# Clearing the unused expert rows with long scatters, and copying other weight chunks to bf16 at other times

**Profile.** The page is one execution under the profiler, slowest core; times in us unless marked ns, Lnnn a source line. Parts: engine busy times, 40 slices in busy tenths (PEclk is TensorE's granted clock), DMA queues, the critical chain, the costliest instruction groups (busy, mean ns, idle before and its releaser), DMA issues.

```text
span 2340.5 us, 44278 instructions; the slowest of 8 cores (2311.5 to 2340.5 us)
## 1 busy us (share of the span) xinstructions
PE 2202.0 (94%) x15652; PEld 1392.1 (59%) x15660; DVE 1065.1 (46%) x2179; ACT 693.6 (30%) x1342; POOL 390.1 (17%) x626
## 2 busy tenths in 40 slices
PE   5899999999999999999899798799989999999997
PEld 4666654556555664566444357387686686775433
DVE  5677775577656765565541131111211212211466
ACT  3454551455425552444221101121211212211000
POOL 1111110121102210121113511011111011011220
PEclk9999999999999999999999899899999999999998
DMA  7999976887779988798796789999999989999998
GB/s 127 181 185 197 178 151 183 229 226 187 151 207 227 195 176 188 220 235 194 166 240 166 200 244 142 187 203 220 230 225 213 194 182 213 204 209 198 253 310 296
DMA packets 122798, 475.95 MB, mean 203 GB/s; under 512 B 17856, under 2 KB 17872, under 8 KB 111568
## 3 DMA queue, kind: packets, MB, share of 16 engines
q0 software_dynamic: 88880, 306.28, 67.5%
q1 hardware_dynamic: 33696, 166.74, 21.0%
HBM read 534.85 MB, written 156.76 MB: 295 GB/s over the span
## 4 chain that ended last, share of the span: by engine, by line
PE 73%; DMA 14%; DVE 7%; issue 4%; another core or an unknown queue 1%; ACT 0%; DVEq 0%; POOL 0%; SPq 0%; ACTq 0%; POOLq 0%
PE ps L799 14%; PE ps L756 14%; PE ps L467 10%; PE ps L767 9%; PE ps L441 7%; PE ps L480 7%; PE ps L452 6%; DMA out<-acc 2%; DVE FW L1151 2%; DMA wr<-wb 2%; PE ps L692 1%; DMA out<-y 1%; DMA wv<-wv_t 1%; DMA y1d<-y 1%; DMA xp<-x_own 1%
## 5 line engine op out<-in xcount | busy, mean ns | idle before, releaser
L799 PE MATMUL ps<-wr,gb 128*128 128x512 bf16 x1120 | 246.6, 383 | 30.4 <-DMA wr<-wb 28.5
L467 PE MATMUL ps<-wv,xT 128*128 128x256 bf16 x2048 | 239.5, 276 | 18.2 <-DVE qt L1216 7.5
L1091 ACT ACTIVATE sil<-ps 128x256 bf16<-128x256 f32 (+2 forms) x160 | 74.9, 470 | 585.2 <-PE ps L756 433.8
L452 PE MATMUL ps<-xT,wq 128*128 128x512 bf16 x1024 | 241.8, 379 | 3.6 <-DVE qt L1216 3.0
L756 PE MATMUL ps<-xg,wr 128*128 128x256 bf16 x2048 | 244.5, 273 | 0.6 <-ACT eos L1111 0.6
L767 PE MATMUL ps<-xg,wr 128*128 128x0 bf16 x2048 | 244.9, 273 | 0.0
L480 PE MATMUL ps<-wo,ob 128*128 128x512 bf16 x1024 | 228.5, 381 | 11.5 <-DVE y L1348 9.3
L441 PE MATMUL ps<-xT,wk 128*128 128x512 bf16 x1024 | 231.4, 379 | 1.7 <-DMA wk<-wkb 1.3
L1497 DVE TENSOR_TENSOR gb<-sil,ps 128x256 bf16<-128x256 bf16 (+1 forms) x128 | 62.4, 488 | 371.4 <-PE ps L756 286.8
L467 PEld LDWEIGHTS ps<-wv,xT 128*128 128x128 bf16 x2048 | 199.3, 99 | 46.0 <-issue 20.6
L1697 POOL DMA_DIRECT2D wr<-w_t x190 | 102.7, 551 | 725.9 <-PE ps L767 280.3
(11 more groups left out here) (174 smaller groups left out, 2641.2 us busy)
## 6 DMA issues: line engine op xcount, KB each, us to landing
wr<-w_t POOLq DMA_DIRECT2D x190, 512.0 KB, 28.6
wr<-wb POOLq DMA_DIRECT2D x50, 512.0 KB, 29.8
wb<-w_t POOLq DMA_DIRECT2D x45, 512.0 KB, 38.6
wv<-wvb POOLq DMA_DIRECT2D x42, 512.0 KB, 6.5
wk<-wkb POOLq DMA_DIRECT2D x40, 512.0 KB, 12.3
wq<-wqb POOLq DMA_DIRECT2D x40, 512.0 KB, 9.1
y1d<-y SPq DMA_DIRECT2D x20, 1024.0 KB, 9.0
xst<-xs SPq DMA_DIRECT2D x40, 512.0 KB
```

The source lines that it names most:

```text
L452: ins = t.matmul(self.ps[:, b, :], self.wq[i % 2][:, k * 128:(k + 1) * 128], self.xT[q % 2][:, k, :], start=(k == 0), stop=(k == 15))
L467: ins = t.matmul(self.ps[:, b, (i % 2) * 256:(i % 2 + 1) * 256], self.x_of(q)[:, k, i * 128:(i + 1) * 128], self.wv[:, k * 256:(k + 1) * 2 ...
L799: ins = t.matmul(self.ps[:, bk, :], lhs, self.wr[c % NRING][:, dg * 512:(dg + 1) * 512], start=(ic == 0), stop=(ic == 7))
L1091: a.activation(self.sil[n % 2][:, 0:w], self.ps[:, self.bank[0, b, ic, s], 0:w], AF.Silu).then_inc(self.a_sil, 1)
```

**Old kernel.**

| what | value |
|---|---|
| time, median of 3 runs | 2361.64 us (2358.62 to 2661.96) |
| the profiled execution's own time | 2342.07 us |
| its span on the slowest core | 2340.5 us (cores: 2311.5 to 2340.5 us) |
| TensorE matmul busy | 2202.0 us, 94% |
| VectorE busy | 1065.1 us, 46% |
| ScalarE busy | 693.6 us, 30% |
| GpSimd busy | 390.1 us, 17% |
| chain that ended last | TensorE 73%, DMA 14%, VectorE 7%, issue 4% |
| bytes moved by the core's DMA engines | 475.95 MB, mean 203 GB/s |
| granted TensorE clock by core | 0.979 to 0.985 |

**Task.**

```python
x = x + attention(layernorm(x), Wq, Wk, Wv, Wo, norm_w)          # x: (4, 4096, 2048)
xf = layernorm(x).reshape(-1, 2048)
weights, idx = jax.lax.top_k(softmax(xf @ gate_w.T), 2)
h = einsum('td,eid->eti', xf, w1)                                # e: 8 experts, i: 1024
g = silu(h) * einsum('td,eid->eti', xf, w3)
eo = einsum('eti,edi->etd', g, w2)
y = einsum('etd,te->td', eo, comb)                               # comb: weights at idx
z = silu(xf @ ws1.T) * (xf @ ws3.T) @ ws2.T                      # the shared expert
out = x + (y + z).reshape(shape)
```

**Patch.** The 40 scatters of one row per index become eight scatters (one per expert) that write runs of five rows, 20 KB per index, from a zeroed buffer of 5 x 2048, then a wait for these eight, then one scatter of single rows for the up to four empty rows of each expert that no whole run covers. The nine are issued together ahead of chunk 25, where before there were groups of five ahead of chunks 27 to 34. VectorE clears the buffer in the second step of block 0 and works out the indices in the third (before: in the fifth); SyncE waits for the last scatter before its first read of slots.

Of the shared expert's 24 chunks now 16 (j = 8 to 23) are copied, before 5; of each expert's 4, before 5; together 48, before 45. No copy is left in the expert part: ten are added in groups 32 to 46 (three at 32, then one every second group) and one in group 77. A chunk that comes from a copy waits for all copies.

```diff
--- before.py
+++ after.py
@@ -51,10 +51,10 @@
             YN[_b, _t, _d] = _y
 NRING = 18
 
-CASTS = [(_e, _j) for _e in (8, 0, 1, 2, 3, 4, 5, 6, 7) for _j in (3, 8, 13, 18, 23)]
+CASTS = [(8, _j) for _j in range(8, 24)] + [(_e, _j) for _e in range(NX) for _j in (5, 11, 17, 23)]
 CAST_OF = {_ej: _n for _n, _ej in enumerate(CASTS)}
-LATE_CASTS = 8
-CAST_AT = {_g: (5 if _g in (48, 64) else 1) for _g in range(48, 77)}
+CAST_AT = {_g: 5 if _g in (48, 64) else 1 for _g in range(48, 78)}
+CAST_AT.update({_g: 3 if _g == 32 else 1 for _g in range(32, 47, 2)})
 
 NACC = 10
 ABUF = [0, 1, 2, 3, 4, 0, 1, 2] + [3, 4, 0, 1, 2, 5] + [3, 4, 0, 1, 2, 5] + [6, 7, 8, 9]
@@ -217,16 +217,23 @@
...
+        self.zero = at("zero", [128, 5 * D], BF16, 32768)
...
@@ -1307,22 +1313,30 @@
             v.tensor_scalar(self.wide[:, :], self.r8[:, :], float(CAP - 256), None, OP.min)
             v.reduce_max(self.flag[:, 0:1], self.cnt[:, :], axis=AX.X).then_inc(self.v_flag, 1)
 
-    def dve_empty(self, v):
-
-        v.wait_ge(self.d_sc[2], 32 * 5)
-        v.memset(self.xn2[2][:, :], 0.0).then_inc(self.v_zero, 1)
-        v.wait_ge(self.p_iota, 4)
-        cb = self.cnt[:, :]
-        cnt = bass.AP(tensor=cb.tensor, offset=cb.offset, ap=[list(cb.ap[0]), [1, NX], [0, 5]])
-        v.tensor_tensor(self.zrow[:, :, :], self.zbase[:, :, :], cnt, OP.add).then_inc(self.v_tmp, 1)
+    def dve_then(self, v, ins):
+        ins.then_inc(self.v_tmp, 1)
         self.nv_tmp += 1
         v.wait_ge(self.v_tmp, self.nv_tmp)
-        v.tensor_tensor(self.zend[:, :, :], self.zrow[:, :, :], self.zend[:, :, :],
-                        OP.is_ge).then_inc(self.v_tmp, 1)
-        self.nv_tmp += 1
-        v.wait_ge(self.v_tmp, self.nv_tmp)
-        v.scalar_tensor_tensor(self.zidx[:, :, :], self.zend[:, :, :], FAR, self.zrow[:, :, :], OP.mult,
-                               OP.add).then_inc(self.v_zero, 1)
+
+    def dve_empty(self, v):
+
+        v.wait_ge(self.p_iota, 6)
+        self.dve_then(v, v.tensor_scalar(self.zc[:, :], self.cnt[:, :], float(CAP), None, OP.min))
+        v.tensor_tensor(self.zo[:, :], self.zp[:, :], self.zc[:, :], OP.is_lt)
+        v.tensor_scalar(self.zm[:, :], self.zw[:, :], 5.0, None, OP.is_lt)
+        self.dve_then(v, v.tensor_tensor(self.zs[:, :], self.zw[:, :], self.zc[:, :], OP.add))
+        v.scalar_tensor_tensor(self.zidx[:, 0:NX], self.zo[:, :], FAR, self.zb[:, :], OP.mult, OP.add)
+        self.dve_then(v, v.scalar_tensor_tensor(self.zm[:, :], self.zw[:, :], 0.0, self.zm[:, :],
+                                                OP.is_ge, OP.mult))
+        self.dve_then(v, v.scalar_tensor_tensor(self.zm[:, :], self.zs[:, :], float(CAP), self.zm[:, :],
+                                                OP.is_lt, OP.mult))
+        self.dve_then(v, v.tensor_tensor(self.zs[:, :], self.zs[:, :], self.ze[:, :], OP.add))
+        self.dve_then(v, v.tensor_tensor(self.zs[:, :], self.zs[:, :], self.zm[:, :], OP.mult))
+        v.reduce_sum(self.zr[:, 0:1], self.zm[:, :], axis=AX.X)
+        self.dve_then(v, v.reduce_sum(self.zr[:, 1:2], self.zs[:, :], axis=AX.X))
+        self.dve_then(v, v.tensor_scalar(self.zr[:, 2:3], self.zr[:, 0:1], -FAR, FAR, OP.mult, OP.add))
+        v.tensor_tensor(self.zidx[:, NX:NX + 1], self.zr[:, 2:3], self.zr[:, 1:2],
+                        OP.add).then_inc(self.v_zero, 1)
 
     def dve_left(self, v, q, step):
         n0 = 4 * (q - 1)
@@ -1503,7 +1517,10 @@
                         self.dve_lg(v, 14 + ic)
                     for step in LATE[ic]:
                         self.dve_left(v, 4, step)
-                if b == 0 and ic == 4:
+                if b == 0 and ic == 1:
+                    v.wait_ge(self.t_wo, 64)
+                    v.memset(self.zero[:, :], 0.0).then_inc(self.v_zero, 1)
+                if b == 0 and ic == 2:
                     self.dve_empty(v)
                 if b == NB - 1:
                     for T in MIXES[ic]:
@@ -1627,14 +1644,17 @@
                                  self.xn2[n % 3][:, :], None, bounds_check=self.limit,
                                  oob_is_err=False).then_inc(self.d_sc[n % 3], 16)
 
-    def pool_empty(self, p, e):
-        if e == 0:
-            p.wait_ge(self.v_zero, 2)
-        for j in range(5):
-            p.indirect_dma_start(self.xs[:, :],
-                                 bass.IndirectOffsetOnAxis(self.zidx[:, e, j:j + 1].bitcast(U32), 0),
-                                 self.xn2[2][:, :], None, bounds_check=self.limit,
-                                 oob_is_err=False).then_inc(self.d_zero[min(e, 1)], 16)
+    def pool_empty(self, p):
+        runs = self.xs.rearrange("(b r) d -> b (r d)", r=5)
+        p.wait_ge(self.v_zero, 2)
+        for e in range(NX):
+            p.indirect_dma_start(runs, bass.IndirectOffsetOnAxis(self.zidx[:, e:e + 1].bitcast(U32), 0),
+                                 self.zero[:, :], None, bounds_check=self.limit5,
+                                 oob_is_err=False).then_inc(self.d_zero[0], 16)
+        p.wait_ge(self.d_zero[0], 16 * NX)
+        p.indirect_dma_start(self.xs[:, :], bass.IndirectOffsetOnAxis(self.zidx[:, NX:NX + 1].bitcast(U32), 0),
+                             self.zero[:, 0:D], None, bounds_check=self.limit,
+                             oob_is_err=False).then_inc(self.d_zero[1], 16)
 
     def pool_gather(self, p, T):
         if T < 3:
@@ -1656,9 +1676,7 @@
 
     def pool_cast(self, p, n):
 
-        late = n >= len(CASTS) - LATE_CASTS
-        p.dma_start(self.wb[n, :, 0:D], self.ffn_weight(*CASTS[n])).then_inc(
-            self.d_cast_late if late else self.d_cast, 16)
+        p.dma_start(self.wb[n, :, 0:D], self.ffn_weight(*CASTS[n])).then_inc(self.d_cast, 16)
 
     def pool_chunk(self, p, c):
 
@@ -1690,14 +1708,12 @@
         n = CAST_OF.get((e, j))
         if n is not None:
             src = self.wb[n, :, 0:D]
-            if n >= len(CASTS) - LATE_CASTS:
-                p.wait_ge(self.d_cast_late, 16 * LATE_CASTS)
-            else:
-                p.wait_ge(self.d_cast, 16 * (len(CASTS) - LATE_CASTS))
+            p.wait_ge(self.d_cast, 16 * len(CASTS))
         p.dma_start(self.wr[c % NRING][:, :], src).then_inc(self.d_wr[c % NRING], 16)
 
     def pool_program(self, p):
         self.limit = p.to_reg(SLOTS - 1)
+        self.limit5 = p.to_reg(SLOTS // 5 - 1)
         p.iota(self.xrow[:, :], [[-1, 128]], channel_multiplier=1,
                allow_small_or_imprecise_dtypes=True).then_inc(self.p_iota, 1)
         p.iota(self.iota8[:, :], [[1, 8]], channel_multiplier=0,
@@ -1710,10 +1726,9 @@
         self.pool_wk(p, 0)
         self.pool_wq(p, 0)
         self.pool_wk(p, 1)
-        p.iota(self.zbase[:, :, :], [[CAP, NX], [128, 5]], channel_multiplier=1,
-               allow_small_or_imprecise_dtypes=True).then_inc(self.p_iota, 1)
-        p.iota(self.zend[:, :, :], [[CAP, NX], [0, 5]], base=CAP, channel_multiplier=0,
-               allow_small_or_imprecise_dtypes=True).then_inc(self.p_iota, 1)
+        for tile, step, mult in ((self.zp, 0, 5), (self.zb, 128, 1), (self.zw, -16, 1), (self.ze, CAP, 0)):
+            p.iota(tile[:, :], [[step, NX]], base=0, channel_multiplier=mult,
+                   allow_small_or_imprecise_dtypes=True).then_inc(self.p_iota, 1)
         p.dma_start(self.nw[:, :], self.nw_t[:, :]).then_inc(self.d_cst, 16)
         p.dma_start(self.gw[:, :], self.gw_t[:, :]).then_inc(self.d_cst, 16)
         self.pool_wv(p, 1, 1)
@@ -1764,11 +1779,8 @@
                 self.pool_scatter(p, 14)
             if c == 24:
                 self.pool_scatter(p, 15)
-            if 35 <= c < 35 + LATE_CASTS:
-                self.pool_cast(p, ncast)
-                ncast += 1
-            if 27 <= c < 27 + NX:
-                self.pool_empty(p, c - 27)
+            if c == 25:
+                self.pool_empty(p)
             self.pool_chunk(p, c)
         for T in range(4, 16):
             self.pool_gather(p, T)
@@ -1855,9 +1867,8 @@
 
     def sp_xst(self, s, e, j):
 
-        if e < 2 and j == 0:
-            s.wait_ge(self.d_zero[e], 80 if e == 0 else 560)
         if e == 0 and j == 0:
+            s.wait_ge(self.d_zero[1], 16)
             for i in range(3):
                 s.wait_ge(self.d_sc[i], 32 * len(range(i, 16, 3)))
             s.wait_ge(self.t_wo, 64)
```

More of the change, by code:

```diff
@@ L219, in __init__ @@
         self.wide = at("wide", [128, 8], I32, o + 5408)
[L220 to L223, removed]
+        self.zp = at("zp", [128, NX], F32, o + 5440)
+        self.zb = at("zb", [128, NX], F32, o + 5472)
+        self.zw = at("zw", [128, NX], F32, o + 5504)
+        self.ze = at("ze", [128, NX], F32, o + 5536)
+        self.zc = at("zc", [128, NX], F32, o + 5568)
+        self.zo = at("zo", [128, NX], F32, o + 5600)
+        self.zm = at("zm", [128, NX], F32, o + 5632)
+        self.zs = at("zs", [128, NX], F32, o + 5664)
+        self.zr = at("zr", [128, 4], F32, o + 5696)
+        self.zidx = at("zidx", [128, 16], I32, o + 5728)
```

(1 more changed line is left out.)

**Outcome.** Run time went down by 2.3%.

The changed kernel takes 2303.51 us (median; 2302.02 to 2308.32) beside 2360.13 us of the kernel before in the same comparison: ratio 0.9769, 95% interval 0.9746 to 0.9792. In a second comparison the same two kernels gave 2300.49 and 2344.19 us, ratio 0.9811 (0.9786 to 0.9837). So it is faster by 1.9 to 2.3%, some 44 to 55 us; the forecast was 2343 us, range 2322 to 2367, and the gain that it forecast was too small.

A forecast was written before the change was run, and what follows sets the result against it. The prediction took TensorE, busy nearly throughout, and full DMA engines as tight at once. Terms of -20, -5, -4, +6 and +4 us sum to -19 us, giving 2343 us, range 2322 to 2367.

The forecast's parts named there:

- Main cause: Expert 0's second product: removing eight weight copies queued ahead of its chunk ends most of a 22.4 us wait, -20 us.
- their side effect: Expert part: the 40 scatters coincide with TensorE's unexplained "issue" gaps, 11.2 us; counted as -5 us.
- The larger shared set: Last shared block: eleven more chunks come as bf16, which may shorten an 8.9 us wait for a sum, -4 us.
- the two charges: One more float32 chunk per expert, +6 us over eight; ten more copies in the third attention group, +4 us.
- the main term: Expert 0's second product: -20 us for taking away the eight weight copies ahead of its chunk.
- the two small terms: Scatters coinciding with "issue" gaps, -5 us; more bf16 chunks in the last shared block, -4 us.
- The feared other side: Expert stages and q=2 pay for added transfers, the stall moves to the next expert: near 2388 us; slower 0.03.

**Why the prediction was too small.**

**Main cause, named rightly and sized too low.** The eight weight copies that the kernel before issued among the chunks refilling the ring for expert 0 delayed its second product. Moving only these eight into the attention part shortened the stretch of expert 0's second product and expert 1's first products from 117.7 to 89.8 us in the mean of the cores, the same as the whole change, and took the kernel from 2343.62 to 2319.74 us (ratio 0.9889, interval 0.985 to 0.9928). By the ratio that is 26 us (17 to 35). The prediction put 20 us on it, out of its own estimate of 18 to 35 us, because the wait on the profiled slowest core was 22.4 us. That was the smallest wait of the eight cores; others waited up to 29.8 us. The slowest core was core 3 although its wait was the smallest, and with 27.9 us gone on the mean core another core became the slowest. If the delay is the copies' DMA time, as an estimate a copy is worth 27.9 / 8 = 3.5 us, inside the 2.3 to 4.4 us that the prediction had worked out from an expert's stretch. Whether the shared queue or the full DMA engines passed the delay on to the chunks is not parted by any run.

**The scatters: off the path for GpSimd's own time, as said; 5 us forecast for their side effect, 9 us measured.** With the nine scatters alone the ratio was 0.9961 (0.9935 to 0.9987), 3 to 15 us, so the 5 us are inside the noise, partly by luck. The prediction read them from a row of 11.2 us in which TensorE waited, in its second products, for nothing that the profile names ("issue"), and said that the scatters coincide with it. On that core only 3.8 us of the row lie under the scatters; 5.6 and 1.8 us lie in block 9 and expert 7. The gaps under the scatters were 11.9 us, most of them in the first products.

In all five profiles taken with the 40 scatters, the cores of one die show such gaps and the other die's do not; in all three with nine scatters no core does, and the first products of block 0 take 112.3 us (once 112.9). In an execution with 40 scatters a core of the affected die worked through 148 matmuls in 45 us at a granted clock of 0.74, a core of the other die through 264 at 1.00. The row of gaps holds only the idle time; the lower of TensorE's two clock levels (1.2 GHz), granted for part of that stretch, does not show in it.

The nine scatters have a price on every core. Block 0's first products and the transposes of expert 0's slots behind them took 128 to 135 us in the mean of the affected die with the 40 scatters, 117 us on the other die, and 123 to 126 us on either die with nine. The mean of all cores did not fall (123.2 us before, 124.8 and 123.2 after); so the gain is looked for on the die with the gaps, and how it comes to 9 us is not shown. The chain of the slowest core after the change (start us, us, what) shows the price.

```profile
1259.82 23.95 DMA xs<-zero,zidx
...
1284.52 3.21 DMA xs<-zero,zidx
...
1290.69 25.94 DMA xst<-xs
...
1316.88 1.86 PE ps L698 x16
```

The eight long scatters take 23.95 us to land, the ninth waits for them, and the first slots come 25.94 us later, 7.2 us too late for TensorE on this core. The prediction said that the wait for the eight scatters was harmless to the chunks, which held, and did not follow it to the reads of slots. How the 40 scatters cause the gaps is not shown: the profile names nothing that TensorE waited for.

**The larger shared set: 4 us forecast, 6 us in the trace.** With the change's copies and the 40 scatters the second product of block 9 took 62.3 us, with only the late copies moved 68.0 us. In time the two kernels are about 9 us apart ((0.9889 - 0.9851) x 2344 us), but measured on two chips and not clear of noise. The prediction named a wait of 8.9 us for a sum on core 3. That wait stayed 8.9 us on core 3, while the waits for sums in block 9 fell from 10.7 to 6.1 us in the mean of the cores.

**The step that failed outright is the two charges, +6 and +4 us.** The prediction priced added DMA work in stretches where, over all, nothing waits for it.

Ten more copies in the third attention group: it read the row of the fourth group (DMA share 0.85). The third itself, from 377 to 627 us on core 3, before and after (us; PE, PEld, DVE, ACT, POOL busy; clock, DMA share, GB/s):

```profile
377.00:627.00 250.00, 242.84 (x1810) 148.80 (x1811) 164.82 (x383) 119.68 (x236) 38.57 (x64) 1.00 0.73 196
```

```profile
377.00:627.00 250.00, 241.36 (x1775) 146.60 (x1774) 160.99 (x377) 117.22 (x231) 40.64 (x66) 0.99 0.88 215
```

The share rises by 0.15 of 250 us, 37.5 us or about 3.75 us a copy (a little low, as three of the ten are issued just ahead of the window), inside the 2.3 to 4.4 us of the prediction, and fits into what was free. From its first scan on VectorE to the first of the fourth group, the third took 268.6 us in the mean of the cores before, and 269.8 and 266.6 us in two profiles of the change. Block 0 starts at 1187.2 us in the mean where it started at 1192.9, but with the nine scatters alone, which add no copy there, at 1187.9.

One more float32 chunk in each expert: from expert 1's second product to block 9 the cores took 590.4 and 585.8 us in the mean in two profiles of the change, 588.7 and 586.0 in two with its copies alone, and in the four kernels that still read five copies per expert 589.1 (before), 586.4, 585.1 and 585.2 us. That is 1.3 us more on average, less than two profiles of one kernel differ; the 6 us are not there. A DMA share of 1.03 in one of these stretches had looked saturated, but the share says that the engines are occupied, not that a consumer waits: in expert 0's first products before, TensorE was busy for 30 of 30 us at a share of 1.02. Core 3 in a stretch of expert 4 and 5, before and after:

```profile
1841.00:1931.00 90.00, 90.00 (x749) 68.10 (x747) 18.18 (x31) 17.54 (x31) 12.67 (x24) 1.00 0.87 185
```

```profile
1798.00:1888.00 90.00, 90.00 (x749) 68.14 (x747) 18.17 (x31) 17.54 (x31) 12.69 (x24) 1.00 0.91 187
```

The extra chunk shows as DMA share, 0.87 to 0.91, and TensorE is busy for all 90 us in both. The stretch of expert 2 and 3, most of what the prediction had read at 1.03, is less clean, again core 3 before and after:

```profile
1654.00:1742.00 88.00, 87.36 (x733) 67.77 (x731) 17.99 (x31) 17.15 (x31) 12.70 (x24) 1.00 1.03 242
```

```profile
1611.00:1705.00 94.00, 88.93 (x734) 68.49 (x733) 17.95 (x31) 17.13 (x31) 12.69 (x24) 0.98 1.03 233
```

After the change TensorE loses 5 us there, but the next stretch takes 93.1 us for 99.1 before. In the mean of the cores the two took 190.6 us before, 191.4 and 188.4 us after.

**Sum.** Forecast -20 -5 -4 +6 +4 = -19 us; measured parts of 26, 9 and 9 us, 44 us in all as in the second comparison of the whole change, and no charge that can be told from nothing. Of the 25 us missed, 10 are the two charges, 6 to 8 the main term, read off the core with the smallest wait, and the rest the two small terms, which the times do not settle one by one. The first comparison gave 0.9769, about 54 us. Between the two the kernel before differs most: it ran at 2356 to 2362 us in the first and at 2333 to 2349 us in the second, the changed kernel at 2302 to 2308 and 2293 to 2301 us. Why is open. The feared other side, that the stall only moves to the next expert, did not happen here, but it did in an experiment: with the eight copies issued some hundred us sooner, still in the expert part, the wait came back on the slowest core as 21.6 and 12.8 us in the stretches before.

**What to carry to other kernels.**

A background transfer costs what it delays, not what it moves: here ten copies of about 3.75 us of DMA time each were free where the DMA engines were 0.73 busy, and eight cost 28 us where they were full and a ring was being refilled through the same queue. So look for the stretch with a free share and a consumer that has its data, and read the share of that very stretch rather than of its neighbour. With several cores, read a stall on all of them: the slowest core's stall need not be the largest, and the gain is set by whichever core is slowest afterwards.

**What the runs showed of the hardware that was not expected.**

The gaps in TensorE's stream during the 40 short scatters struck all four cores of one die and none of the other in each profiled execution (die 0 in one, die 1 in four), and the first products of block 0 took up to 127.4 us there in place of 112.3 (131.5 us where copies stood among the scatters). The cause is open.
